# Value bias taken to the output's bias, and spreads of keys and queries placed later, in a one-core transformer kernel

## The diff under test

The bias of the values is no longer added by a matmul of one row in each value tile; since the rows of a softmax sum to one, its product with the output weights is added to the output's bias instead, made once at the start of each non-causal attention. And the duos of spreads are given out differently: before, one and a half per entry of the front and then one per step; after, one per entry of the front and then one in every second step. By the schedule 20 of 27 duos lie in the front of a non-causal attention (27 before) and 8 of 30 in the causal front (12 before).

```diff
@@ attention_schedule
-        share = (3 * (st - begin + 1) + 1) // 2 if st < 0 else sent + 1
-        while sent < min(share, len(duos)):
+        while sent < min(st - begin + 1 if st < 0 else -begin + st // 2 + 1, len(duos)):
             e["jobs"].append(("spread", sent))
             sent += 1
@@ build
-    FBV = sb("FBV", D, F32, 1)
+    FBV = sb("FBV", 1)
...
-        loads += [(FBV[:, :], f_bqkv[2 * D:3 * D].rearrange("(o d) -> o d", o=1)), (FBO[:, :], f_bo.partition_broadcast(P)),
+        loads += [(FBV[:, :], f_bqkv[2 * D:3 * D].rearrange("(p o) -> p o", o=1)), (FBO[:, :], f_bo.partition_broadcast(P)),
@@ attention
+        BVB, BO = arena(18432, P), arena(18560, P)
+
+        def pool_value_bias(pool):
+            pool.tensor_copy(BVB, FBV[:, 0:1].to_broadcast([P, P])).then_inc(s["bv"], 1)
+
+        def pe_value_bias(pe):
+            pe.wait_ge(s["bv"], 1)
+            pe.matmul(bank(7)[:, 0:P], BVB, W[:, 3 * D:4 * D], start=True, stop=True).then_inc(s["bvo"], 1)
+
+        def dve_value_bias(dve):
+            dve.wait_ge(s["bvo"], 1)
+            dve.tensor_tensor(BO, bank(7)[:, 0:P], FBO[:, :], ALU.add).then_inc(s["bo"], 1)
@@ pe_project
-                if not causal:
-                    pe.matmul(dst, ONES[0:1, :], FBV[:, :], start=True, stop=False)
-                ins = pe.matmul(dst, XT[c][:, P * i:P * i + P], W[:, 2 * D:3 * D], start=causal, stop=True)
+                ins = pe.matmul(dst, XT[c][:, P * i:P * i + P], W[:, 2 * D:3 * D], start=True, stop=True)
@@ pool_residual
+            pool.wait_ge(s["bo"], 1)
-            pool.tensor_tensor(u, u, FBO[:, :].unsqueeze(1).to_broadcast([P, TILES, D]), ALU.add).then_inc(s["u"], 1)
+            pool.tensor_tensor(u, u, BO.unsqueeze(1).to_broadcast([P, TILES, D]), ALU.add).then_inc(s["u"], 1)
@@ the programs of POOL, DVE and PE
+                else:
+                    pool_value_bias(pool)
...
                 dve_stats(dve, 1)
+                if not causal:
+                    dve_value_bias(dve)
                 dve_normalise(dve, 0)
...
+                if not causal:
+                    pe_value_bias(pe)
                 pe_turn(pe, 0)
                 pe_turn(pe, 1)
                 if causal:
                     pe.wait_ge(s_wtc, 2)
+                else:
+                    pe.wait_ge(s["bo"], 1)
                 pe_project(pe, 0)
```

More of the change, by code:

```diff
@@ L409, in attention @@
         s = phase_sems("attention", ("st", "mv", "ve", "rstd", "xh", "turned", "xt", "qk", "a0", "r1", "a1", "a2k", "a2q", "vp", "vt", "u",
-                                     "filled", "drained", "score", "max", "part", "minus", "rows", "pv", "kept", "rcp", "done", "masked"))
+                                     "filled", "drained", "score", "max", "part", "minus", "rows", "pv", "kept", "rcp", "done", "masked", "bv", "bvo", "bo"))
         keys, groups, start, steps, units, early, duos, sched = attention_schedule(causal)
```

## What the kernel has to compute

```python
xn = _ln(x, ln1_g, ln1_b)
qkv = xn @ Wqkv + bqkv
q, k, v = jnp.split(qkv, 3, axis=-1)
...
scores = jnp.einsum('bqhd,bkhd->bhqk', q, k) / jnp.sqrt(jnp.float32(dh))
attn = jax.nn.softmax(scores, axis=-1)
ctx = jnp.einsum('bhqk,bkhd->bqhd', attn, v).reshape(b, s, d)
x = x + ctx @ Wo + bo
```

## Where the time went without the edit

| | |
|---|---|
| median of 3 runs | 2451.19 us (2450.14 to 2452.04) |
| profiled execution, its own time | 2454.75 us |
| span of its profile | 2452.7 us |
| PE busy | 2202.7 us, 90% |
| DVE busy | 1813.5 us, 74% |
| ACT busy | 1716.1 us, 70% |
| POOL busy | 303.9 us, 12% |
| mean granted clock of TensorE | 0.901 |

### Profiler output for the unedited kernel

How to read it: one execution, slowest core, us unless ns; L and a number is a source line. 1 busy time by engine, 2 the same in 40 slices (tenths; PEclk the granted TensorE clock), 3 DMA queues, 4 the chain that set the end, 5 groups by cost and what they waited for, 6 DMA issues and landing times. The chain is left out here.

```text
span 2452.7 us, 38178 instructions
## 1 busy us (share of the span) xinstructions
PE 2202.7 (90%) x14283; PEld 732.3 (30%) x14283; DVE 1813.5 (74%) x2235; ACT 1716.1 (70%) x3432; POOL 303.9 (12%) x559
## 2 busy tenths in 40 slices
PE   7898899979999999999976958899999999999677
PEld 3232222233122222222225844412222222222366
DVE  5568889424899999999905359369999999995233
ACT  4677778744588888888872523357888888888433
POOL 3111110013000000000004054130000000000122
PEclk7899999875699999999997979658999999999789
DMA  3000000000000000000002100000000000000111
GB/s 103 2 2 2 1 2 2 1 0 1 1 1 1 1 1 2 1 1 1 2 1 70 41 15 1 1 1 1 1 2 1 1 1 2 1 1 1 39 51 53
DMA packets 34308, 25.38 MB, mean 10 GB/s; under 512 B 4718, under 2 KB 30812, under 8 KB 34140
## 3 DMA queue, kind: packets, MB, share of 16 engines
q1 hardware_dynamic: 32092, 18.92, 2.6%
q0 software_dynamic: 2048, 4.20, 0.6%
HBM read 14.52 MB, written 7.86 MB: 9 GB/s over the span
## 5 line engine op out<-in xcount | busy, mean ns | idle before, releaser
L700 DVE TENSOR_REDUCE MX<-PS 128x2 f32<-128x1024 f32 (+2 forms) x1344 | 1529.8, 1182 | 182.1 <-PE PS L628 131.4
L755 ACT ACTIVATE AR<-PS 128x512 f32<-128x512 f32 (+2 forms) x2688 | 1349.8, 588 | 207.9 <-PE PS L648 207.2
L628 PE MATMUL PS<-KT,QT 64*128 64x512 bf16 (+3 forms) x2688 | 860.8, 396 | 25.1 <-DVE MX L700 22.3
L648 PE MATMUL PS<-QT,KT 64*128 64x512 bf16 (+2 forms) x2688 | 812.8, 380 | 71.7 <-ACT AR L755 34.8
L661 PE MATMUL PS<-AR,V 128*9 128x512 f32 (+3 forms) x5376 | 692.0, 587 | 0.8 <-POOL AR L731 0.6
L648 PEld LDWEIGHTS PS<-QT,KT 64*128 64x128 bf16 x2688 | 204.8, 94 | 851.8 <-ACT AR L755 698.6
L628 PEld LDWEIGHTS PS<-KT,QT 64*128 64x128 bf16 x2688 | 190.2, 94 | 277.7 <-DVE MX L700 266.6
L574 PE MATMUL PS<-AR,SEL 32*128 32x512 bf16 x576 | 147.4, 579 | 9.1 <-ACT KT L587 5.9
L738 DVE RECIPROCAL RC<-AR 128x16 f32<-128x16 f32 x48 | 11.8, 245 | 154.6 <-ACT AR L768 154.6
L661 PEld LDWEIGHTS PS<-AR,V 128*9 128x9 f32 x5376 | 79.9, 88 | 154.5 <-issue 132.2
L719 POOL CAST MP<-NM 128x16 bf16<-128x16 f32 x48 | 9.5, 198 | 854.1 <-DVE NM L707 854.1
(11 more groups left out here) (191 smaller groups left out, 1483.1 us busy)
## 6 DMA issues: line engine op xcount, KB each, us to landing
QT<-in_L_ffn_W_dram SPq DMA_DIRECT2D x2, 2048.0 KB, 8.2
AR<-slot_in_dram SPq DMA_DIRECT2D x12, 256.0 KB, 4.4
slot_out_dram<-AR SPq DMA_DIRECT2D x48, 64.0 KB, 1.5
W2S<-in_L_ffn_W_dram SPq DMA_DIRECT2D x8, 256.0 KB
slot_in_dram<-QT SPq DMA_DIRECT2D x1, 1536.0 KB, 7.5
QT<-AR SPq DMA_DIRECT2D x96, 6.0 KB
X<-in_L_attn_a_x_dram SPq DMA_DIRECT2D x4, 256.0 KB, 4.0
out_dram<-X SPq DMA_DIRECT2D x1, 1024.0 KB, 5.1
```

Source lines behind the costliest of these rows:

```text
L628: ins = pe.matmul(dst, q, k, start=True, stop=not diagonal)
L648: pe.matmul(dst[:, lo:CHUNK], k, q, start=True, stop=True).then_inc(s["filled"], 1)
L700: dve.tensor_reduce(mx_[:, i % 2, tt, 2 * pair:2 * pair + 2, part], src, AX.X, ALU.max).then_inc(s["max"], 1)
L755: act.activation(dst, SB[n % 3][:, lo:CHUNK], ACT.Exp, scale=SCALE).then_inc(s["drained"], 1)
```

## Timing with the edit

The edit saved 2.2% of the run time.

| | before | after |
|---|---|---|
| median | 2451.61 us (4 runs) | 2398.07 us (4 runs, 2395.33 to 2400.38) |
| ratio of the times, 95% interval | | 0.9781, 0.9764 to 0.9798 |
| profiled execution, its own time | 2454.75 us | 2395.33 us |

A forecast was written before the change was run, and what follows sets the result against it. The prediction took PE as the limit at the lower granted clock, 0.50 to 0.54. Value bias 16 us, non-causal spreads 4 us and causal spreads 3 us sum to 23 us gained, so 2428 us, range 2414 to 2442.

The forecast's parts named there:

- The bias: Projection of each non-causal attention: removing one-row matmuls (10.2 us of PE, weight loads mostly hidden) gains 8 us net, 16 us together.
- Spreads, non-causal: Non-causal fronts and steps 0 to 12: seven duos moved gain 9 us, give back 7; net 2 us each, 4 together.
- The row of the spreads: Non-causal front, before step 0: a duo of spreads priced from it at 38.4/25.7 = 1.5 us of PE.
- 1 us a duo: Non-causal steps 0 to 12: price of each duo of spreads returning there, 7 us back per attention.
- step of 2.3 us: Stretch 700:1100, read for steps 0 to 12: a step takes 2.3 us, PE 98%, DVE 96%, ACT 88%.
- Spreads, causal: Causal attention: four duos leave the front, the rest go into every second step; 3 us gained.
- 1.5 us a duo: Front before step 0, non-causal: PE time priced for one duo of spreads, about 1.5 us.
- a stretch of the steps at 0.93: Causal attention, stretch 100:120: no engine full but PE, at 17.5 of 20 us; 3 us gain counted.
- The way to the other side: Spreads inside 13 steps keep clock at 0.50, costing some 15 us per attention, causal too: 2456 us; slower 0.06.

## Review

### Why the prediction was wrong, point by point

**The main cause.** Of the 53.5 us, moving the value bias brings the larger part: moved alone, it took the kernel from 2453.2 to 2413.6 us. It does so because a matmul of one row stood between every two matmuls of 128 rows, and each change of shape made the matmul behind it wait. At the lower clock the records of these matmuls (two for each) start 0.36 us apart in alternation and 0.21 us apart without it; at a granted clock of 1.00, 0.21 us in alternation and 0.14 us in runs of eight of one shape. With the bias matmuls kept in number and order but made 128 rows tall, the kernel took 2423.0 us, and its two projections lost 17.6 and 19.3 us of the 20.1 and 20.0 us; kept at one row but put in runs of four, 2431.2 us. So the count of the matmuls is the small part, and the alternation the large one. The Trainium skill, page "TensorEngine Tiling (Array Packing)", section "Key Properties", says that changing the tiling mode, and not only the tile, drains TensorE; the spacings would fit that if a one-row matmul runs in another mode than one of 128 rows, which no trace here shows.

**The bias, 8 us per attention forecast, 20.1 us measured.** This is the step that failed, as the prediction put it: "The one-row matmuls of line 516 take 10.2 us of it, weight loads mostly hidden". It priced the bias matmuls by their own busy time. The weight loads were not hidden: in alternation a weight load starts with its own matmul (both at 562.40 us), with all matmuls 128 rows tall 0.21 us ahead of it (538.46 and 538.67 us). So the value matmuls between them, untouched by the diff, paid too and fell from 10.4 to 4.9 us, and the granted clock of the projection rose from 0.56 to 0.79 of 2.4 GHz, with the query and key matmuls falling from 14.6 to 12.2 us. The prediction took the lower clock as given. In the three runs in which the shapes alternate less or not at all (bias moved alone, 128 rows, runs of four) the clock of the first projection is 0.79, 0.79 and 0.78; in the kernel before and with the placing changed alone, where they alternate, it is 0.56. That the clock rises with the alternation gone is shown; by what the chip decides is not. How the 20.1 us divide between waits and clock was not separated. An estimate from the spacings: 64 records, each 0.15 us nearer to the next, are 9.6 us if all of them run at the lower clock.

**Spreads, non-causal: 2 us per attention forecast, 4.7 us measured in the first and 4.5 us in the second.** The direction and the mechanism held. Seven duos of spreads left the front, which fell by 14.8 us where 9 were forecast, to 51.8 us with DVE busy 47.3 us of it; the forecast had named DVE as the next limit with 47 us. PE's busy time in the front fell from 61.5 to 51.0 us, the 10.5 us that the forecast had for the moved work before it took some off for DVE. Its mistake was to count that work alone: PE also sat idle 5.1 us of the front before and 0.8 us after. The row of the spreads that the prediction rested on carried a sign of this: 3.5 us of idle time, most of it waiting for ACT to empty a bank. Steps 0 to 12 gave back 10.1 us, where 7 were forecast at 1 us a duo; with the placing changed alone they gave back 7.4 us in the first attention, at a granted clock of 0.96 in place of 0.87. The forecast's step of 2.3 us is also a misreading, of little weight: 163 steps fill the 400 us of its row, 2.45 us each.

**Spreads, causal: 3 us forecast, 8.6 us measured.** The front fell from 28.9 to 15.5 us, though only 4 of its 12 duos left, some 6 us of PE work at the forecast's own 1.5 us a duo. PE's busy time in it fell from 27.4 to 12.9 us, with the granted clock at 0.52 before and 1.00 after; with the placing changed alone it was 15.6 us at 1.00, with the old placing and the bias moved 28.5 us at 0.53. So the placing brings the higher clock here, and the forecast, which read a stretch of the steps at 0.93, had no term for it. Why the clock rises in this front, and stays at 0.51 in the non-causal one that lost seven duos, no run shows. From step 0 to step 42 the moved duos cost 18.2 - 13.4 = 4.8 us on balance. Whether one duo in every second step is better than one in each was not tried by itself.

**The way to the other side** was that spreads inside the steps hold the clock at the lower level through step 12. They did not: the clock in that stretch is 0.87 against 0.91 before.

**The sum.** Counted from the two traces: twice 20 us in the projections, twice 4.6 us in non-causal fronts and steps, and 8.6 us in the causal attention make 58 us, against 59.3 us between the spans of the two profiled executions and 53.5 us between the medians.

### What to carry to other kernels

A tiny matmul that adds a bias by one row is not priced by its own busy time: look at the spacing of the matmuls around it, and where shapes alternate, group them by shape (22.0 us here), pad the small one to the rows of its neighbours (30.2 us), or move the bias out altogether (39.7 us). Where a stretch runs at the lower granted clock with PE as the limit, the rows of a stretch at the higher one give the second end of the range, since a change of PE's work may change the clock as well: here it rose in the projections (0.56 to 0.79) and in the causal front (0.52 to 1.00), and not in the non-causal front (0.50 to 0.51). And read the idle time beside a group's busy time: work that moves takes its waits with it.

### What the runs showed of the hardware that was not expected

Matmul records of 128 columns, every second pair one-row, start 0.36 us apart at the lower clock and 0.21 us apart at a granted clock of 1.00; in runs of eight of one shape, one-row or 128-row, they start 0.14 us apart at 1.00.

The spreads (32 rows) and score units (64 rows) of the non-causal front show a price of the change too. In the trace before, from 585 to 643 us at a granted clock of 0.50, a pair of matmuls starts 0.40 to 0.43 us after a pair of its own shape and 0.56 to 0.57 us after one of the other, where PE did not idle between them. No run changed their order.

A PE that is busy for 51.0 of 51.8 us, with spreads of 32 rows and score units of 64 rows, stood at a granted clock of 0.51 through that stretch, while the 400 us of later steps, busy 390 us, were granted 1.00. The two look alike in busy share and differ twofold in clock.
